# Cross-attention with a mixture of experts on eight cores: the keys split and projected slice by slice, V's first half ahead of the query, and expert weights issued by landings

## The edit

The four slices of keys and context (ck) are loaded ahead of x, then the first half of V's weights, the query's weights and V's second half. The splits of ck and of V's weights are made per slice instead of per pair of slices, and TensorE projects all three key tiles as each slice lands. The slices 0 and 1 of V (tiles 1 and 0) and the transposes of x stand ahead of the query's projection, and most of V's tile 2 ahead of the first scores. Newton's steps run once for the three key tiles and once for the query. The products of one slice go hi·hi, lo·hi, hi·lo, each waiting only for its own parts. The split of unit 3 into its lo part moves behind the gate. Unit 7 no longer waits for all scores; units 1 and 2 wait for the landing of the query's and V's weights, and units 5 to 9 (the sixth to the tenth) for the landing of the unit two before.

```diff
-    BATCHES = [range(0, 4)]
+    BATCHES = [range(0, 3), range(3, 4)]
+    HI_CASES = [(0, 0), (1, 0), (0, 1)]
...
-            sp.dma_start(x_sb[:, :], x_in).then_inc(head_in, 16)
             for k in range(KT):
                 sp.dma_start(ck[:, k, :], ck_in[:, k, :]).then_inc(ck_landed[k], 16)
+            sp.dma_start(x_sb[:, :], x_in).then_inc(head_in, 16)
+            halves = [slice(i * KT // 2, (i + 1) * KT // 2) for i in range(2)]
+            sp.dma_start(w_v[:, halves[0], :], w_qv[1][:, halves[0], :]).then_inc(wv_in[0], 16)
             for i in range(2):
-                ks = slice(i * KT // 2, (i + 1) * KT // 2)
-                sp.dma_start(w_q[:, ks, :], w_qv[0][:, ks, :]).then_inc(wq_in[i], 16)
-            for i in range(2):
-                ks = slice(i * KT // 2, (i + 1) * KT // 2)
-                sp.dma_start(w_v[:, ks, :], w_qv[1][:, ks, :]).then_inc(wv_in[i], 16)
+                sp.dma_start(w_q[:, halves[i], :], w_qv[0][:, halves[i], :]).then_inc(wq_in[i], 16)
+            sp.dma_start(w_v[:, halves[1], :], w_qv[1][:, halves[1], :]).then_inc(wv_in[1], 16)
...
-                if u == RAW:
-
-                    sp.wait_ge(scores_done, STEPS)
...
+                if u == 1:
+
+                    sp.wait_ge(wq_in[1], 16)
+                elif u == 2:
+                    sp.wait_ge(wv_in[1], 16)
+                elif RAW_CK <= u < FIRST_LATER:
+
+                    wait_raw(sp, u - 2)
                 sp.dma_start(raw[i][:, :, :], w_moe[3 * j + which]).then_inc(raw_in[i], 16)
...
-            sc.wait_ge(xt_done, 1)
-            nc.scalar.activation(xt[:, :, :].rearrange("p k t -> p (k t)"), v0_bank[:, 0:KT * N], ACT.Copy).then_inc(xt_made, 1)
-            context_hi(0)
-            key_weights_hi(0)
-            context_hi(1)
-            key_weights_hi(1)
+            for k in range(KT):
+                context_hi(k)
+                key_weights_hi(k)
+            value_weights_hi(0)
+            value_weights_hi(1)
             squares(0)
             squares(1)
+            sc.wait_ge(xt_done, 1)
+            nc.scalar.activation(xt[:, :, :].rearrange("p k t -> p (k t)"), tr_bank[0][:, 0:KT * N], ACT.Copy).then_inc(xt_made, 1)
             squares(2)
-            value_weights_hi(0)
-            value_weights_hi(1)
+            rsqrt_guess(0)
+            value_weights_hi(2)
             squares(3)
-            rsqrt_guess(0)
+            value_weights_hi(3)
+            rsqrt_guess(1)
+            copy_v(1)
             keys_turned(0)
+            copy_v(0)
             query_turned()
-            copy_v(1)
-            copy_v(0)
             keys_turned(1)
...
+            dve.wait_ge(id_made, 2)
+            nc.vector.tensor_reduce(parity[:, :], id32.rearrange("p (r e d) -> p e r d", e=RH, d=HD), AX.XY, ALU.add).then_inc(parity_made, 1)
+            for k in range(KT):
+                context_lo(k)
+                key_weights_lo(k)
             dve.wait_ge(head_in, 16)
             nc.vector.bn_stats(stats_x[:, :], x_in_sb).then_inc(bn_x, 1)
...
-            context_lo(0)
-            key_weights_lo(0)
-            context_lo(1)
-            key_weights_lo(1)
+            value_weights_lo(0)
+            value_weights_lo(1)
             sums(0)
             sums(1)
             sums(2)
-            value_weights_lo(0)
-            value_weights_lo(1)
-            sums(3)
             newton_steps(0)
             normed(0)
+            value_weights_lo(2)
+            sums(3)
+            value_weights_lo(3)
+            newton_steps(1)
             normed(3)
...
-            split_lo(3)
...
-            split_lo(4)
+            split_lo(3)
...
-            ahead = 5
+            ahead = 4
...
+            def project_keys(k):
+
+                for n, (a, b) in enumerate(HI_CASES):
+                    pe.wait_ge(wk_hi_made, k + 1)
+                    if a == 1:
+                        pe.wait_ge(c_lo_made, k + 1)
+                    if b == 1:
+                        pe.wait_ge(wk_lo_made, k + 1)
+                    for t in range(1, MTS):
+                        r0, rows = MT[t]
+                        last = nc.tensor.matmul(projected(ITEMS.index(("k", t))), c_parts[a][:, k, r0:r0 + rows], wk_parts[b][:, k, :],
                                                 start=(k == 0 and n == 0), stop=(k == KT - 1 and n == 2))
...
-            pe.wait_ge(head_in, 16)
-            keep_warm(5, at_bank[:, 1, :])
-            pe.wait_ge(id_made, 2)
-            pe.wait_ge(xn_made, 1)
+            keep_warm(8, at_bank[:, 1, :])
             for k in range(KT):
-                last = nc.tensor.transpose(v0_bank[:, k * N:(k + 1) * N], xhat[:, k * P:(k + 1) * P], id32[0:N, 0:N])
-            last.then_inc(xt_done, 1)
-            project_first_keys()
-            project_k(1, range(KT // 2))
-            project_k(2, range(KT // 2))
-            project_k(1, range(KT // 2, KT))
-            project_k(2, range(KT // 2, KT))
+                project_first_keys(k)
+                project_keys(k)
+            project_v(1, [0])
+            project_v(0, [0])
+            turn_x()
+            project_v(1, [1])
+            project_v(0, [1])
             project_q()
-            project_v(1, range(KT // 2))
-            project_v(0, range(KT // 2))
-            project_v(1, range(KT // 2, KT))
-            project_v(0, range(KT // 2, KT - 1))
+            for k in range(KT // 2, KT):
+                project_v(1, [k])
+                project_v(0, [k])
             turn_projected(0)
+            project_v(2, range(KT // 2))
             turn_projected(3)
-            project_v(0, range(KT - 1, KT))
+            project_v(2, [KT // 2])
             turn_projected(1)
             pe.wait_ge(consts, CONSTS_V)
             scores(0)
             turn_projected(2)
-            project_v(2, range(KT // 2))
+            project_v(2, [KT - 1])
             scores(1)
             values(0)
             values(1)
-            project_v(2, range(KT // 2, KT))
             scores(2)
```

More of the change, by code:

```diff
@@ L322, in _ @@
                 elif i == RAW_V:
-                    sp.wait_ge(wv_lo_made, 2)
+                    sp.wait_ge(wv_lo_made, KT)
                 elif i == RAW_Q:
@@ L327, in _ @@
                     sp.wait_ge(kq_done, len(ITEMS))
-                    sp.wait_ge(c_lo_made, 2)
+                    sp.wait_ge(c_lo_made, KT)
+                if u == 1:
[4 more added lines that the diff above has]
+                    wait_raw(sp, u - 2)
                 sp.dma_start(raw[i][:, :, :], w_moe[3 * j + which]).then_inc(raw_in[i], 16)
@@ L457, in _, with context_hi, key_weights_hi, value_weights_hi @@
-            key_weights_hi(1)
+            def context_hi(k):
+                sc.wait_ge(ck_landed[k], 16)
+                nc.scalar.activation(c_parts[0][:, k, :], ck[:, k, D:D + M + M % 2], ACT.Copy).then_inc(c_hi_made, 1)
+            def key_weights_hi(k):
+                sc.wait_ge(ck_landed[k], 16)
+                nc.scalar.activation(wk_parts[0][:, k, :], ck[:, k, 0:D], ACT.Copy).then_inc(wk_hi_made, 1)
+            def value_weights_hi(k):
+                sc.wait_ge(wv_in[2 * k // KT], 16)
+                nc.scalar.activation(wv_parts[0][:, k, :], w_v[:, k, :], ACT.Copy).then_inc(wv_hi_made, 1)
@@ L579, in outputs, with context_lo, key_weights_lo, value_weights_lo @@
                                                accum_out=added[:, b:b + 1]).then_inc(o_normed, 1)
[L581 to L584, removed]
+            def context_lo(k):
+                dve.wait_ge(c_hi_made, k + 1)
+                nc.vector.tensor_tensor(c_parts[1][:, k, :], ck[:, k, D:D + M + M % 2], c_parts[0][:, k, :].bitcast(F32),
                                         ALU.subtract).then_inc(c_lo_made, 1)
[L587 to L590, removed]
+            def key_weights_lo(k):
+                dve.wait_ge(wk_hi_made, k + 1)
+                nc.vector.tensor_tensor(wk_parts[1][:, k, :], ck[:, k, 0:D], wk_parts[0][:, k, :].bitcast(F32),
                                         ALU.subtract).then_inc(wk_lo_made, 1)
[L593 to L596, removed]
+            def value_weights_lo(k):
+                dve.wait_ge(wv_hi_made, k + 1)
+                nc.vector.tensor_tensor(wv_parts[1][:, k, :], w_v[:, k, :], wv_parts[0][:, k, :].bitcast(F32),
                                         ALU.subtract).then_inc(wv_lo_made, 1)
@@ L611, in _ @@
                                     ALU.add, ALU.mult).then_inc(q_eps_made, 1)
-            dve.wait_ge(id_made, 2)
-            nc.vector.tensor_reduce(parity[:, :], id32.rearrange("p (r e d) -> p e r d", e=RH, d=HD), AX.XY, ALU.add).then_inc(parity_made, 1)
-            context_lo(0)
-            key_weights_lo(0)
-            context_lo(1)
-            key_weights_lo(1)
+            value_weights_lo(0)
+            value_weights_lo(1)
             sums(0)
@@ L744, in project_q, with project_first_keys @@
                 last.then_inc(kq_done, 1)
[L746 to L760, removed]
```

(51 more changed lines are left out.)

## The program it belongs to

```python
def reference(x, ctx, Wq, Wk, Wv, gate_w, w_gate, w_up, w_down):
    # attention: 32 heads of 16
    q = layernorm(x) @ Wq.T
    kv = concat([ctx @ Wk.T, ctx @ Wv.T], -1).reshape(b, m, 32, 16, 2); k, v = kv[..., 0], kv[..., 1]
    q, k = rmsnorm(q), rmsnorm(k)                           # per head, eps 1e-6
    x = x + softmax(q @ k.T * 16 ** -0.5) @ v
    # experts: 16 of 352, the 6 with the largest softmax of the gate count
    h = layernorm(x)
    cw = top6(softmax(h @ gate_w.T))                        # 0 elsewhere
    return x + sum(cw[:, e] * (silu(h @ w_gate[e].T) * (h @ w_up[e].T)) @ w_down[e].T for e in range(16))
```

## The kernel as it stood

| | before |
|---|---|
| median of three runs | 148.87 us |
| the profiled execution's own time | 148.75 us |
| its span (slowest core; all cores 145.4 to 147.0) | 147.0 us |
| PE, DVE, ACT busy | 137.8, 117.7, 93.2 us |
| granted TensorE clock, mean of each core | 0.999 to 1.0 |
| HBM read | 38.77 MB, 265 GB/s over the span |

### Profiler output for the unedited kernel

The page is one execution under the profiler, slowest core; times in us unless marked ns, Lnnn a source line. Parts: engine busy times, 40 slices in busy tenths (PEclk is TensorE's granted clock), DMA queues, the critical chain, the costliest instruction groups (busy, mean ns, idle before and its releaser), DMA issues.

```text
span 147.0 us, 2230 instructions; the slowest of 8 cores (145.4 to 147.0 us)
## 1 busy us (share of the span) xinstructions
PE 137.8 (94%) x865; PEld 96.1 (65%) x865; DVE 117.7 (80%) x141; ACT 93.2 (63%) x95; POOL 2.0 (1%) x18
## 2 busy tenths in 40 slices
PE   0997999999898999999999999999999999999992
PEld 0514747766674777777777777777777777777781
DVE  0436377999988699989989899898989989798341
ACT  4146162486888799859767695977778785931110
POOL 3000000000000100000000000000000000000000
PEclk9999999999999999999999999999999999999999
DMA  4999999999507999999999999999999999400001
GB/s 96 205 312 299 325 351 326 330 355 341 203 0 256 292 290 310 314 319 363 339 321 348 343 339 343 352 341 334 328 346 346 341 350 328 198 0 4 0 0 56
DMA packets 6387, 39.11 MB, mean 266 GB/s; under 512 B 830, under 2 KB 1030, under 8 KB 2154
## 3 DMA queue, kind: packets, MB, share of 16 engines
q1 hardware_dynamic: 6378, 38.98, 80.3%
HBM read 38.77 MB, written 0.20 MB: 265 GB/s over the span
## 4 chain that ended last, share of the span: by engine, by line
PE 86%; DMA 7%; issue 2%; ACT 2%; DVE 1%; SPq 1%
PE g_bank L916 21%; PE u_bank L916 21%; PE y_bank L937 19%; DMA ck<-in_ck 7%; PE v_bank L774 6%; PE k_bank L760 4%; PE s_bank L801 3%; PE at_bank L927 3%; PE q_bank L743 2%; PE acc_bank L820 2%; ACT probs L424 1%; PE lg_bank L966 1%; PE g_bank L966 1%; SPq L303 1%; PE k_bank L750 1%
## 5 line engine op out<-in xcount | busy, mean ns | idle before, releaser
L528 DVE TENSOR_TENSOR w_lo<-raw,w_hi 128x2048 fp32r<-128x2048 f32 x33 | 74.6, 2284 | 0.1
L379 ACT ACTIVATE w_hi<-raw 128x2048 fp32r<-128x2048 f32 x29 | 55.3, 1918 | 9.5 <-DMA raw<-in_w_moe 6.9
L937 PE MATMUL y_bank<-w_hi,a_hi 128*100 128x512 f32 x40 | 15.8, 395 | 0.0
L937 PE MATMUL y_bank<-w_hi,a_lo 128*100 128x512 f32 x40 | 15.7, 394 | 0.0
L937 PE MATMUL y_bank<-w_lo,a_hi 128*100 128x512 f32 x40 | 15.7, 392 | 0.0
L498 ACT ACTIVATE a_hi<-at_bank 128x400 fp32r<-128x400 f32 x11 | 5.5, 504 | 15.7 <-PE at_bank L927 15.6
L916 PE MATMUL u_bank<-w_hi,h_hi 128*100 128x512 f32 x44 | 14.3, 407 | 0.0
L916 PE MATMUL g_bank<-w_hi,h_hi 128*100 128x512 f32 x44 | 13.9, 396 | 0.1
L916 PE MATMUL u_bank<-w_hi,h_lo 128*100 128x512 f32 x44 | 13.8, 394 | 0.0
L916 PE MATMUL g_bank<-w_lo,h_hi 128*100 128x512 f32 x44 | 13.8, 394 | 0.0
L916 PE MATMUL u_bank<-w_lo,h_hi 128*100 128x512 f32 x44 | 13.7, 393 | 0.0
(11 more groups left out here) (139 smaller groups left out, 176.7 us busy)
## 6 DMA issues: line engine op xcount, KB each, us to landing
raw<-in_w_moe SPq DMA_DIRECT2D x33, 1024.0 KB, 16.6
ck<-in_ck SPq DMA_DIRECT2D x4, 448.0 KB, 7.5
w_q<-in_w_qv SPq DMA_DIRECT2D x2, 512.0 KB, 11.5
w_v<-in_w_qv SPq DMA_DIRECT2D x2, 512.0 KB, 13.3
x_sb<-in_x SPq DMA_DIRECT2D x1, 200.0 KB
out<-x SPq DMA_DIRECT2D x2, 100.0 KB
gate_w<-in_gate SPq DMA_DIRECT2D x1, 32.0 KB, 13.5
```

Of the source, the lines that this page charges most:

```text
L379: nc.scalar.activation(part(u, 0)[:, :, :], raw[raw_index(u)][:, :, :], ACT.Copy).then_inc(hi_made, 1)
L528: nc.vector.tensor_tensor(part(u, 1)[:, :, :], raw[raw_index(u)][:, :, :], part(u, 0)[:, :, :].bitcast(F32), ALU.subtract).then_inc(lo_mad ...
L937: last = nc.tensor.matmul(y_bank[0:N, :], a_parts[j % 2][a][:, f, :], part(u, b)[:, f, :], start=(j == 0 and f == 0 and n == 0), stop=(j = ...
```

## Timing with the edit

Run time went up by 2.0%.

The changed kernel took 151.97 us in the middle of its four runs at full clock (150.76 to 152.31) against 148.4 to 148.9 us before: the ratio of the means is 1.0205, interval 1.0133 to 1.0278. It was forecast faster, and it is about 2% slower.

The account below looks back on a forecast made before the run. TensorE was taken to bound the kernel from 47.66 us on, so only earlier time could be saved: 0.8 (query's end) + 1.2 (to scores) + 1.9 (to experts) = 3.9 us, 148.87 - 3.9 = 145.0 us, range 142.8 to 147.3.

Parts of the forecast that it names:

- the one on the eighth unit of expert weights: Expert weight loads: earlier issue of unit 7 fills the DMA's pause around 40 us, so weights should be early enough.
- The keys' end: First part, key products: three quarters fall into gaps between landings, so they end near 14.0 instead of 18.9 us.
- The query's end: After the keys: 2.8 us of V products, 0.9 transposes, 0.4 waits, 3.43 query; ends about 21.5 instead of 22.3.
- From the query to the first scores: Stretch of 7.0 us before: Newton of the query alone, normed right after it, saves about 1.2 us.
- shorter Newton steps: Query to first scores: Newton of the query alone works on 32 elements in place of 128; part of the 1.2 us.
- From the scores to the experts: Stretch of 18.3 us: 9 of 12 products of V's last tile move ahead, 2.1 us of TensorE, 1.9 counted.
- The experts: From 47.66 us on TensorE-bound; gain only from the time before, if weight splits keep up; unit 3's some 2 us ahead.
- The way that I named as the strongest to the other side: First chunks: late V and query weights and VectorE one unit behind make TensorE wait; 148.5 us, no separate chance given.

## Looking back

### Why the prediction was wrong

The forecast was 145.0 us (142.8 to 147.3), a gain of 3.9 us; the measured time is about 152 us, 2% slower than before.

**The main cause: the pause in the loads was not idle time to be filled.** The step that failed is the one on the eighth unit of expert weights: its earlier issue "fills the pause of the DMA around 40 us", which was counted as a help and given no cost. Filled, the pause left TensorE's next block of instructions, a DMA load of 16 KB, late behind or among the weights. Counted from a fixed place in TensorE's list, 256 instructions ahead of where the block was needed, the load began after 2.5 to 3.2 us before and after 3.0 to 6.5 us in the changed kernel. TensorE is through with the 256 instructions in about 6 us and goes on 1.2 to 1.5 us after the block has landed. Six of eight cores stood idle for 0.95 to 3.15 us, and the three that stood longest fell to half the clock (1.2 of 2.4 GHz) for 3.4 to 6.8 us, so that 64 value products took 2.83 instead of 1.62 us. The slowest cores ended at 149.8 us and the fastest, with no idle time there, at 144.7 us.

Two experiments show this. The kernel before with only this wait taken out took 152.2 to 152.6 us, ratio 1.0233 (1.014 to 1.0326), idle for 2.0 to 2.8 us on every core; the whole change gave 1.0205 (1.0133 to 1.0278). Putting 20 instructions in front of the changed kernel moved the idle time by 20 instructions. How the loss of the changed kernel divides between the filled pause and the new order of work stays open: with the wait put back into it no execution had all cores at full clock, so there is no time to compare, and 4 of 14 cores at full clock still lost it for a while, as against 12 of 44 without it. There TensorE, on the cores with an early clock, comes to the 256 instructions about 2 us sooner than in the kernel before, ahead of the pause in the loads.

The Trainium skill, "TensorE: Matmul & The Clock Gate", part 1, has 1.2 GHz for an idle engine and 2.4 GHz for a busy one; the trace agrees in that, between the granting of the full clock and the end, the clock was halved only behind such a stall. Its length alone did not decide: in the changed kernel 2.06, 2.33 and 3.15 us brought the fall and 0.95, 1.23 and 1.78 us did not, but with the wait put back 1.78 us did on one core, and in the old order without it 2.56 us did not on another.

**The keys' end, forecast at 14.0 us.** It came at 14.2 to 16.7 us, at 15.0 on the core with the shortest span. I took the landings as the limit, but TensorE was busy without a break from the first slice on: 32 products take 9.0 us at full clock, and where the full clock was granted only near 10 us (one core of the profiled execution, at 9.6 us), the first eight took 4.4 us, against 3.4 us on the fastest core and 2.3 us for the eight of a later slice. Before, the engine waited for landings anyway, and a late clock cost little: on the core where it came at 11.4 us the keys ended at 18.6 us, between 17.4 and 18.9 on the others. As the slowest core counts, this takes the gain on its own: in the changed kernel with the wait back, cores with the late clock ended at 146.8 and 147.1 us, those with the early one at 144.2 and 145.1 us, and the slowest core before at 147.0 us.

**The query's end, forecast at 21.5 us.** It was 21.56 on the fastest core, but by luck, as its two halves missed by 1 us each way (the keys 1 us later, and no 0.4 us of waits for V's weights and transposes of 0.35 instead of 0.9 us). On the core with the late clock it was 23.3 us, and on another core V's weights did come late and cost 0.85 us.

**From the query to the first scores, forecast at 5.8 us instead of 7.0.** It was 6.6 us. The 1.2 us were put down to shorter Newton steps, but neither chain waits for Newton's steps there: TensorE is full in both. Before, it ran 24 products of V and 12 transposes in this stretch; after, 21 and 12, since 12 products had moved out of it and 9 into it. The 0.4 us gained are 0.3 us of products and less than 0.1 us of transposes and waits; Newton's steps gave nothing that these chains show.

**From the scores to the experts, forecast at 16.4 us instead of 18.3.** It was 16.8 us on the fastest core, so 1.5 of 1.9 us; 20.4 and 21.8 us on the two slowest, by the idle time and the clock.

**The experts.** Weights early enough, and the split of unit 3 behind the gate in time: right. From first expert product to end it was 99.2 to 99.3 us before and 99.4 to 99.7 us after. The way that I named as the strongest to the other side was late landings and VectorE a unit behind; of it only the 0.85 us for V's weights on one core came true. The one that made the loss was not in the forecast.

In sum the fastest core starts its experts at 44.99 us, and the same core did at 47.42 us before: 2.4 us of the forecast 3.9. It is a best case. Counting each core of each execution of the changed kernel, the 32 that kept the full clock had spans of 143.9 to 148.3 us, mean 145.9; the kernel before had 145.1 to 148.0 us, mean 146.0, in 132 such spans measured beside the later experiments. So the typical core had hardly a gain even without the halved clock. Short idle times and late clocks would explain that, but their shares were not measured.

### What to carry to other kernels

Before filling a pause in the data queue (here that alone cost 2.3% in the old order), look in the DMA view for the rows of kind "instruction" and for the stretch in which TensorE uses instructions fastest (small matmuls; here 256 in about 6 us against 26 us among the experts): leave the queue short when the block for that stretch is due. An "issue" wait of a microsecond or more between two instructions with no semaphore between them, at the same place on several cores, is the sign; a few extra instructions in front show whether it moves with the count. Putting the pause back is no cure when TensorE's work has moved ahead of it. And sum a stretch by the engine that is full in it: a saving in another engine's chain counts for nothing there, only work that leaves the full one does.

### What the runs showed of the hardware that was not expected

- A load of 16 KB of instructions takes 0.9 to 2.0 us once it runs. Counted from the place in TensorE's list 256 instructions ahead of where it was needed, it began 2.5 to 3.2 us later in the kernel before, where the data queue ran empty, and up to 6.5 us later in the changed kernel; TensorE, where it stood waiting, resumed 1.2 to 1.6 us after the landing in every run.
- Behind a stall of 1.8 us or more TensorE lost half its clock on many cores, for 3.4 or 6.8 us; the loss from a 3.15 us stall was 5.0 us in the end.
- The moment at which the full clock was granted at the start varied from 3.8 to 12.5 us between cores and executions.
